# Attention over a context in a decoder layer: plain values per pair of heads and a separate output projection, in place of values folded with the output weights

**Profiler page.** How to read it: one execution, slowest core, us unless ns; L and a number is a source line. 1 busy time by engine, 2 the same in 40 slices (tenths; PEclk the granted TensorE clock), 3 DMA queues, 4 the chain that set the end, 5 groups by cost and what they waited for, 6 DMA issues and landing times.

```text
span 316.7 us, 7206 instructions
## 1 busy us (share of the span) xinstructions
PE 280.4 (89%) x2516; PEld 193.1 (61%) x2516; DVE 214.3 (68%) x866; ACT 176.8 (56%) x519; POOL 188.7 (60%) x207
## 2 busy tenths in 40 slices
PE   2985949899999849879999999986989999999997
PEld 0874415864456724457777777876866437944496
DVE  5479999999999475575566566985783476524311
ACT  3269624478555404389989898986572535123300
POOL 3129897996983032379788778898640199128600
PEclk9999788999999978999999999996899999999999
DMA  7920000000000353877466645574200760085001
GB/s 220 288 70 1 1 1 0 4 0 0 1 0 3 81 151 119 242 235 231 143 192 180 198 145 182 170 201 96 63 0 2 205 161 0 7 239 159 0 2 33
DMA packets 28261, 31.88 MB, mean 101 GB/s; under 512 B 5632, under 2 KB 20416, under 8 KB 28224
## 3 DMA queue, kind: packets, MB, share of 16 engines
q1 hardware_dynamic: 27936, 31.34, 33.9%
q10 hardware_dynamic: 288, 0.07, 0.1%
HBM read 20.94 MB, written 10.45 MB: 99 GB/s over the span
## 4 chain that ended last, share of the span: by engine, by line
PE 56%; DVE 27%; ACT 9%; POOL 3%; issue 3%; DMA 1%; DVEq 0%; POOLq 0%
PE ps L1646 8%; PE ps L1595 6%; PE ps L1629 6%; PE ps L1631 6%; PE ps L1543 5%; DVE ps L1085 5%; PE ps L1407 5%; DVE ps L1088 5%; PE ps L1522 5%; DVE ps L1077 4%; ACT region L876 4%; PE ps L1583 4%; DVE region L1094 4%; PE ps L1563 4%; PE ps L1469 2%
## 5 line engine op out<-in xcount | busy, mean ns | idle before, releaser
L876 ACT ACTIVATE region<-region,nmax 128x120 f32<-128x120 f32 x128 | 48.8, 385 | 6.6 <-DVE nmax L1185 6.6
L641 POOL TENSOR_TENSOR region<-region,maskadd 128x480 f32<-128x480 f32 x32 | 42.0, 1333 | 13.6 <-DMA region<-rel_rows 13.6
L1595 PE MATMUL ps<-hvo,region 120*128 120x128 f32 x256 | 34.8, 286 | 5.7 <-DVE region L1208 3.7
L1595 PEld LDWEIGHTS ps<-hvo,region 120*128 120x128 f32 x256 | 31.6, 196 | 8.4 <-DVE region L1208 4.9
L676 POOL TENSOR_TENSOR region<-region,hvo 128x512 f32<-128x512 f32 x22 | 27.4, 1269 | 15.4 <-DMA hvo<-pw_rows 13.1
L1306 DVE TENSOR_TENSOR region<-hk,ps 128x512 f32<-128x512 f32 x28 | 19.2, 685 | 24.8 <-ACT hk L888 24.8
L888 ACT ACTIVATE hk<-ps 128x512 f32<-128x512 f32 x28 | 16.7, 595 | 32.9 <-PE ps L1631 32.8
L656 POOL TENSOR_TENSOR region<-region,rden 128x480 f32<-128x480 f32 x32 | 32.0, 1000 | 2.5
L1085 DVE TENSOR_REDUCE ps<-ps 128x8 f32<-128x96 f32 x128 | 33.1, 259 | 0.0
L1088 DVE TENSOR_TENSOR ps<-region,ps 128x80 f32<-128x80 f32 x128 | 30.7, 240 | 0.4 <-POOL region L564 0.3
L1077 DVE TENSOR_TENSOR ps<-region,ps 128x80 f32<-128x80 f32 x128 | 30.2, 236 | 0.0
(11 more groups left out here) (171 smaller groups left out, 546.9 us busy)
## 6 DMA issues: line engine op xcount, KB each, us to landing
rel_rows<-region SPq DMA_DIRECT2D x32, 302.0 KB, 3.1
region<-rel_rows SPq DMA_DIRECT2D x64, 120.0 KB, 3.0
hvo<-pw_rows SPq DMA_DIRECT2D x8, 256.0 KB, 5.0
region<-in_W SPq DMA_DIRECT2D x2, 512.0 KB, 4.3
hvo<-pw_rows SPq DMA_DIRECT2D x4, 224.0 KB, 4.2
hvo<-pw_rows SPq DMA_DIRECT2D x4, 192.0 KB, 4.1
hvo<-pw_rows SPq DMA_DIRECT2D x4, 160.0 KB, 4.3
xs<-in_x SPq DMA_DIRECT2D x2, 256.0 KB, 3.6
```

What stands on the lines that cost most here:

```text
L641: nc.gpsimd.tensor_tensor(rel[:, m % 3, half, :, :].rearrange("p k (j b) -> p k j b", b=2), rel[:, m % 3, half, :, :].rearrange("p k (j b) ...
L876: ins = nc.scalar.activation(pbuf[:, k % 4, b, :], pbuf[:, k % 4, b, :], ACT.Exp, bias=nmax[:, c:c + 1], accum_out=rsum[:, c:c + 1])
L1595: ins = nc.tensor.matmul(ps[:, Y_BANK, bl * C:(bl + 1) * C], pT[:, k % 4, bl, :], hvo[:, g * GB + bl, q, place * C:(place + 1) * C], start ...
```

**Old kernel.**

| | us |
|---|---|
| time, median of 3 (316.1 to 317.06) | 316.97 |
| the profiled execution's own time | 318.48 |
| its span | 316.7 |
| TensorE busy, whole span | 280.4 |
| VectorE busy, whole span | 214.3 |
| ScalarE busy, whole span | 176.8 |
| GpSimd busy, whole span | 188.7 |
| 170 to 190 us: TensorE / VectorE / ScalarE busy, of 20 | 20.00 / 12.29 / 17.68 |
| 210 to 220 us: TensorE busy, of 10; granted clock | 6.41; 0.83 |
| 220 to 230 us: TensorE busy, of 10; granted clock | 9.28; 0.83 |

**Task.**

```python
hv = (v @ Wv).reshape(Bq, Lk, D_V, N_HEADS)
...
attn = jax.nn.softmax(attn, axis=2)
out = jnp.einsum('bijn,bjdn->bidn', attn, hv)
hw = jax.nn.sigmoid(q @ head_w)
out = out * hw[:, :, None, :]
out = out.reshape(Bq, Lq, D_V * N_HEADS) @ Wo + residual
```

**Patch.** The values stay plain: 64 columns a head, 1024 in all, so the context part has two units of 512 columns for each sequence instead of four, and the unit that multiplied `Wv` with `Wo` becomes a transposition of `Wv`. In the attention the weighted values of a pair are computed transposed, head 2m into partitions 0 to 63 and head 2m+1 into 64 to 127 of one PSUM bank, which is the odd transposes' bank. VectorE copies that bank at the beginning of the next step (`heads_out`), and TensorE multiplies it with the pair's rows of `Wo` late in that step (`project_heads`). The residual addition of the first group moves from step `HALF` to `HALF + 1`; in steps from 16 on the odd transposes move behind the scores.

```diff
-                    [("vo", 0, q) for q in range(4)] + \
-                    [("v", b, q) for b in range(B) for q in range(4)]
-        CTX_PARTS = (7, 14, 22, 30, 38, 46, 53, len(CTX_UNITS))
+                    [("wv", 0, q) for q in range(2)] + \
+                    [("v", b, q) for b in range(B) for q in range(2)]
+        CTX_PARTS = (5, 10, 16, 22, 27, 32, 36, len(CTX_UNITS))
...
+            def heads_out(m):
+
+                dve.wait_ge(heads_ps, m + 1)
+                if m >= 2:
+                    dve.wait_ge(y_ps, m - 1)
+                nc.vector.tensor_copy(heads[:, m % 2, :], ps[:, HEADS_BANK, :]).then_inc(heads_ready, 1)
...
+                    if i == 0 and s > VALUES:
+                        heads_out(s - VALUES - 1)
...
-                if s == HALF:
+                if s == HALF + 1:
                     attended(0)
...
+            heads_out(NP - 1)
+            hidden(0, UP_EARLY - 1)
             attended(1)
-            hidden(0, UP_EARLY - 1)
...
+                if k % 2 and k > 1:
+                    pe.wait_ge(heads_ready, k // 2)
...
-            def values(k):
-
-                g, n = k // XH, k % XH
-                q, place = quad(n)
-                turned(k)
-                if g and n == 0:
+            def values(m):
+
+                g, p = m // PAIRS, m % PAIRS
+                for k in pair(m):
+                    turned(k)
+                for bl in range(GB):
+                    for k in pair(m):
+                        r = 64 * (k % 2)
+                        ins = nc.tensor.matmul(ps[r:r + 64, HEADS_BANK, bl * T:(bl + 1) * T],
+                                               hv[:, g * GB + bl, p * 128 + r:p * 128 + r + 64], pT[:, k % 4, bl, :],
+                                               start=True, stop=True)
+                ins.then_inc(heads_ps, 1)
+
+            def project_heads(m):
+
+                g, p = m // PAIRS, m % PAIRS
+                pe.wait_ge(heads_ready, m + 1)
+                if m == 0:
+                    pe.wait_ge(ld["Wo"], 16)
+                if g and p == 0:
                     pe.wait_ge(y_ready, g)
                 for bl in range(GB):
-                    ins = nc.tensor.matmul(ps[:, Y_BANK, bl * C:(bl + 1) * C], pT[:, k % 4, bl, :],
-                                           hvo[:, g * GB + bl, q, place * C:(place + 1) * C],
-                                           start=(n == 0 and bl == 0), stop=(n == XH - 1 and bl == GB - 1))
+                    ins = nc.tensor.matmul(ps[:, Y_BANK, bl * C:(bl + 1) * C], heads[:, m % 2, bl * T:(bl + 1) * T],
+                                           Wo_s[:, p, :], start=(p == 0 and bl == 0),
+                                           stop=(p == PAIRS - 1 and bl == GB - 1))
                 ins.then_inc(y_ps, 1)
...
-                if s >= NP:
-                    turn(2 * (s - VALUES) + 1)
                 if SCORES <= s < NP + SCORES:
                     scores(s - SCORES)
...
-                if VALUES <= s < NP:
+                if s == STEPS - 1:
+                    for i in EARLY_UPS[s]:
+                        up(0, i)
+                if s >= VALUES:
                     turn(2 * (s - VALUES) + 1)
...
-                if s == STEPS - 1:
-                    for i in EARLY_UPS[s]:
-                        up(0, i)
+                if s > VALUES:
+                    project_heads(s - VALUES - 1)
                 if s >= VALUES:
-                    for k in pair(s - VALUES):
-                        values(k)
+                    values(s - VALUES)
...
             turn_shares(0)
+            project_heads(NP - 1)
```

More of the change, by code:

```diff
@@ L63, in layer @@
         hr = sb("hr", [128, PAIRS, NPOS])
-        Wo_s = qn
-        hvo = hvo_s[0:J, :, :, :]
+        hv = hvo_s[0:J, :, 0:2, :].rearrange("p b q n -> p b (q n)")
+        Wo_s = hvo_s[:, GB - 1, 2:4, :].rearrange("p a (q c) -> p (a q) c", c=C)
+        heads = hvo_s[:, B - 1, 2:4, :]
         turn_s = sb("turn_s", [128, 2 * T + J])
@@ L115, in cut @@
                                **dict(zip(names, shape)))
-        VO = cut(4, 4 * C)
+        Wv_s = cut(4, 4 * C)[:, 0:2, :].rearrange("p a n -> p (a n)")
         hist = cut(RING, DH, COLS)
@@ L275, in layer @@
         y_ps = sem("y_ps")
+        heads_ps = sem("heads_ps")
+        heads_ready = sem("heads_ready")
         y_ready = sem("y_ready")
@@ L385, in layer @@
         S_BANK, FULL_BANKS, HQ_BANK, PT_BANKS, Y_BANK, MISC = 0, (2, 5), 3, (4, 7), 6, 7
+        HEADS_BANK = PT_BANKS[1]
         def misc_bank(g):
@@ L415, in stored_rows @@
             return rel_rows[m * T * HALVES * 4 * REACH:(m + 1) * T * HALVES * 4 * REACH]
-        def quad(n):
-            return 2 * (n // 8) + n % 2, (n % 8) // 2
         def up_bank(u):
@@ L712, in ctx_out @@
                                          ACT.Copy).then_inc(ctxp_ev, 1)
-                elif kind == "vo":
-                    nc.scalar.activation(VO[:, h, :], ps[:, CTX_BANK + i % 3, :], ACT.Copy).then_inc(ctxp_ev, 1)
-                else:
-                    nc.scalar.activation(hvo[:, a, h, :], ps[0:J, CTX_BANK + i % 3, :], ACT.Copy).then_inc(ctxp_ev, 1)
+                elif kind == "wv":
+                    nc.scalar.activation(Wv_s[:, h * 4 * C:(h + 1) * 4 * C], ps[:, CTX_BANK + i % 3, :],
+                                         ACT.Copy).then_inc(ctxp_ev, 1)
+                else:
+                    nc.scalar.activation(hv[:, a, h * 4 * C:(h + 1) * 4 * C], ps[0:J, CTX_BANK + i % 3, :],
+                                         ACT.Copy).then_inc(ctxp_ev, 1)
             def ctx_part_out(part):
@@ L862, in turned_out @@
                 act.wait_ge(pT_ps, k + 1)
-                act.wait_ge(y_ps, k - 3)
+                act.wait_ge(heads_ps, k // 2 - 1)
                 nc.scalar.activation(pT[:, k % 4, :, :], ps[0:J, PT_BANKS[k % 2], :].rearrange("p (b i) -> p b i", b=GB),
@@ L1206, in turned_out @@
                 if k >= 4:
-                    dve.wait_ge(y_ps, k - 3)
+                    dve.wait_ge(heads_ps, k // 2 - 1)
                 nc.vector.tensor_copy(pT[:, k % 4, :, :], ps[0:J, PT_BANKS[k % 2], :].rearrange("p (b i) -> p b i", b=GB)
                                       ).then_inc(pT_ready, 1)
+            def heads_out(m):
[3 more added lines that the diff above has]
+                nc.vector.tensor_copy(heads[:, m % 2, :], ps[:, HEADS_BANK, :]).then_inc(heads_ready, 1)
             def shift(g, stage):
@@ L1317, in attended @@
                 b0, b1 = g * GB, (g + 1) * GB
-                dve.wait_ge(y_ps, (g + 1) * XH)
+                dve.wait_ge(y_ps, (g + 1) * PAIRS)
                 nc.vector.tensor_tensor(qn[:, b0:b1, :], qn[:, b0:b1, :],
@@ L1396, in ctx_project @@
                     ins.then_inc(ctxp_ps, 1)
-                elif kind == "vo":
-                    for n in range(XH):
-                        q, place = quad(n)
[L1400 to L1404, removed]
+                elif kind == "wv":
+                    for q in range(4):
+                        ins = nc.tensor.transpose(ps[:, bank, q * C:(q + 1) * C], WvT_s[:, 4 * h + q, :], ident[:, :])
                     ins.then_inc(ctxp_ps, 1)
                 else:
-                    nc.tensor.matmul(ps[0:J, bank, :], ctxT_s[:, a, :], VO[:, h, :],
+                    if a == 0 and h == 0:
+                        pe.wait_ge(ctxp_ev, i)
+                    nc.tensor.matmul(ps[0:J, bank, :], ctxT_s[:, a, :], Wv_s[:, h * 4 * C:(h + 1) * 4 * C],
                                      start=True, stop=True).then_inc(ctxp_ps, 1)
@@ L1480, in _ @@
                     pe.wait_ge(ld["Wv"], 16)
-                    pe.wait_ge(ld["Wo"], 16)
                 ctx_part(m)
```

**Estimate beforehand.** The prediction took TensorE to bound the steady attention steps and waits the last six. Plus 1, 0.7 and 1 us against minus 0.7 and 2 us summed to 0: 317.0 us, range 313.5 to 320.5.

**Outcome.** Slower: a run takes 2.7% more time than it did.

The changed kernel takes 325.62 us (median of 4, 323.42 to 326.88) against 316.91 us before: a ratio of 1.0273, 95% interval 1.0204 to 1.0342, or 8.7 us slower.

The account below looks back on a forecast made before the run.

Parts of the forecast that it names:

- less work in the scan: Scan: value work taken out gives little, as VectorE ends the stage nearly together with TensorE; minus 0.7 us.
- the late steps: Last six steps, bound by waits: the older pair's projection fills gaps, scores come earlier; 0.5 us in four steps, minus 2 us.
- The strongest way to slower: Behind the scan: TensorE, less busy in the scan, gets a lower clock (0.83), short transposes and projections run slower; 320 us.
- the tail that gains nothing: Part of the 320 us slower case: the tail's expected gain of 2 us in the last steps does not come.
- The steady steps: Ten attention steps without TensorE gap: projection 0.97 us plus heads 1.0 to 1.1, about 0.1 us more each; plus 1 us.
- VectorE's extra copy: Steady steps: about 0.7 us a step, fitting into VectorE's idle time, its load being 12.3 of 20 us.
- The last copy and projection: End of the attention: one copy and one projection hang behind the last values; about plus 1 us.
- Moving the first group's residual addition: The addition moves a step later, right in front of its group's statistics; about plus 0.7 us.

Follow-up runs that it names:

- context part alone: The kernel before with only the change's context work, its division and one more wait; heads 8 to 15 take folded values of heads 0 to 7: 320.42 us, ratio 1.0101.
- value units late: The changed kernel with the same context work divided otherwise over the scan, position terms as early as before and the 18 value units late: 321.82 us, ratio 1.0123.
- attention part alone: The changed kernel with the context work of before in amount and division, repeats written where nothing reads: 319.72 us, ratio to before 1.0076.
- gap bridged: The changed kernel with three unused matmuls of 512 columns in TensorE's gap ahead of the scan's last sums: 322.22 us, ratio to before 1.0161.
- value units twice: The changed kernel with each of the 16 matmuls of the plain values in the scan done twice into the same bank: 329.01 us, ratio to before 1.0379.
- copy of the heads early: The changed kernel with VectorE's copy of the heads moved, from step 16 on, to the end of its own step: 325.15 us, ratio to before 1.0239.

**Why the prediction was wrong.**

The forecast was no change, 317.0 us with a range to 320.5 us; it came out at 325.62 us, 8.7 us slower. Three of its steps failed: less work in the scan was to gain 0.7 us, and the scan and the way behind it became 3.0 us longer; the late steps were to gain 2 us and became 2.0 us longer; and the attention's first steps, which the sum left at nothing, became 3.4 us longer in the profiled execution.

The main cause is that the change took context work off TensorE in the scan, which left it idle just ahead of the scan's end, and its clock fell to half for the chain of short steps behind: the context part of the change alone, with the attention as before, made the kernel 1.0% slower (interval 0.7 to 1.3%, about 3.2 of the 8.7 us), and in its profile 2.2 us of that stand in the way behind the scan. In the trace of the changed kernel TensorE waits 2.58 us for GpSimd's last products and then works at a granted clock of 0.50 from 104 to 112 us, where the kernel before has 1.00; from the first transposition behind the scan to the first query product it takes 12.87 us instead of 10.65. The context part alone has the same gap (2.60 us), the same clock from 104 to 108 us and 12.84 us. With the context work given back in amount and division, and the new attention kept, the clock was 1.00 from 104 to 112 us and the stretch took 10.49 us. With 2.6 us of unused matmuls put into the gap, the eight transpositions behind the scan ran at 1.00, the clock fell behind them, and the stretch took 11.85 us.

The Trainium skill, page "TensorE: Matmul & The Clock Gate", section "HAM oscillation — how this bites in real kernels", describes a kernel whose TensorE waits between short bursts and begins each next one at the low clock. The trace agrees in part: behind its wait the granted clock is still 1.00 from 102 to 103 us and 0.67 from 103 to 104, and the 16 instructions that start at 102.63 us took 3.05 us, against 1.99 us with the wait filled.

Point by point:

- *Less work in the scan gains 0.7 us, since VectorE ends it nearly together with TensorE.* This step failed. It took TensorE's spare time as free. The scan took 0.8 us longer and the way behind it 2.2 us longer. The scan's part comes from the division of the units: position terms came later, and VectorE waited 2.1 us for GpSimd. With those terms as early as before, and the value units late, that wait was gone and the scan took 1.3 us less than before the change. So the gain existed, and the placement lost it.
- *The strongest way to slower is a lower clock of TensorE behind the scan, 320 us.* The mechanism was right, but the sum went without it. By that sum 2 of the 3 us above 317 are the tail that gains nothing, so the clock was priced at about 1 us; the way behind the scan alone took 2.2 us longer. A second fall of the clock, in the attention's first steps, was not in it.
- *The steady steps cost 0.1 us more each, 1 us in all, and VectorE's extra copy fits into its idle time.* Right in kind, too high: projection and values take 0.89 + 1.07 us where the folded values took 1.94, and eight steps together, copy included, lost 0.2 us. Two half-array products side by side do overlap: 16 instructions take 1.07 us, 0.067 us each, against 0.121 us for the full-size ones before. The Trainium skill, page "TensorEngine Tiling (Array Packing)", section "Key Properties", says that separate tiles can load weights and multiply in parallel; the trace agrees, with 0.067 us an instruction.
- *The last copy and projection hang behind the last values, plus 1 us.* Right: from the start of the last values to the next up-product it was 1.90 us before (241.77 to 243.67) and 2.88 us after (249.18 to 252.06).
- *The late steps gain 2 us, as projection fills gaps and scores come earlier.* This step failed in sign. From the twelfth to the last scores the kernel did gain 1.0 us (26.15 to 25.12), but from there to the fourth up-product it lost 3.0 (16.08 to 19.08), of which 1.0 is the end just named. The forecast overlooked that heads and odd transposes share a bank, so that transposes wait for VectorE's copy (0.82 and 1.46 us). Moving that copy forward shortened this part to 18.17 us, so the wait is worth about 0.9 us of it; but it lengthened the part up to the last scores to 26.39 us, put a wait of 1.52 us for ScalarE behind the transposes, and gained no time in all. What makes the remaining 1 us or so of the 3.0 stays open. With the attention part alone the kernel was 0.8% slower (0.5 to 1.0%, about 2.4 us). This loss does not need a lower clock: with the gap bridged the clock was 1.00 in all of the late steps, and they took 44.09 us, against 44.20 in the changed kernel.
- *Moving the first group's residual addition a step later costs 0.7 us.* It falls into the same late stretch and was not measured by itself.
- *Nothing was said of the attention's first steps.* From the first to the fourth scores the profiled execution lost 3.4 us. All of it is there at the third scores (11.69 us behind the first before, 15.28 after), ahead of the first block of the new values at 154.1 us, so the new instructions of the attention do not make it. The first rows from memory came later (GpSimd began with them 17.0 us behind the first query product, 136.46 less 119.45, against 15.2 us before), TensorE ran dry, and its clock fell a second time. In the eight profiles the loss grows with that delay: none at 15.1 to 15.2 us (before, gap bridged, context part alone), 0.6 at 15.7 (value units late), 1.3 at 15.9 (value units twice), 1.4 at 16.2 (attention part alone), 3.3 at 16.9 (copy of the heads early) and 3.4 at 17.0; the clock fell to 0.50 in this stretch in the last four and in no other. Why the rows come late stays open. A store of them made its reader wait 1.3 us in the changed kernel and none before, but also 1.3 us with the value units late and none in the attention part alone, so this wait does not settle it.

The two parts alone come to about 3.2 and 2.4 us, together 5.6 of the 8.7 us. By the profiles the rest lies in those first steps. That is not shown by the times: each kernel has one profile, the changed kernel's is of its slowest execution, and its four executions themselves lie between 323.42 and 326.88 us. Nor is it shown that both parts are needed for the rest, as the intervals of the sum and of the whole overlap.

**What to carry to other kernels.**

Work taken off an engine that has time to spare is not free where its clock depends on what it did: look at what it does just ahead of the next latency-bound stretch, and price that stretch at both clocks. When work beside a chain is cut, divide the remainder anew by what waits for it, so that early consumers keep their time: here the scan went from 72.61 to 70.47 us by the division alone. A result that gets its own pass through PSUM and shares a bank there has its copy in the chain of what shares it; look for what the copy's place costs on both sides before moving it.

**What the runs showed of the hardware.**

Unused work made a kernel faster: three matmuls of 512 columns, put where TensorE waited, took it from 325.62 to 322.22 us. Filling that one gap only moved the fall of the clock: TensorE worked at 1.00 through 104 us, was idle for 1.96 us ahead of the first transposition, and stood at 0.50 from 108 us. With the value units late, TensorE was idle for 1.61 us, worked for two microseconds at 1.00 and was idle again for 1.97 us, and within this second gap the clock was already at 0.50 (0.94 from 101 to 102 us, 0.50 from 102). With the context work of before, in amount and division, the clock was 1.00 from 104 to 112 us.
